# Sorting seven instead of five columns of edge records in each group on TensorE, with operands one group older

### Which function is being tuned?

```python
edge_index = jnp.stack([src, dst])
h = relu(layernorm(x)); x = x + L0(h, W1, b1, W2, b2, edge_index)      # two graph convolutions
h = relu(layernorm(x)); x = x + L1(h, edge_index, edge_attr_2, ...)    # edge messages, softmax by dst
h = relu(layernorm(x)); x = x + L2(h, src, dst, ...)                   # three attention layers
h = relu(layernorm(x)); x = x + L3(h, edge_index, ...)                 # one attention layer with loops
```

### Which lines change?

Seven columns are sorted in each group instead of five, so 147 columns instead of 105, and 245 are scattered. TensorE sorts in group n what ScalarE made in group n - 2, not n - 1, and two sets of operands are left for the end. The second set of weighted and one-hot operands lies in the buffer of `x` after the first layer norm has read it, and `x` is loaded again during the convolutions; the bias is added from the seventh block on instead of the fourth.

```diff
-SORT = 5
+SORT = 7
 SORTED = SORT * (G - 8 + 1)
 SCATTERED = T - SORTED
 VALUES = 9
+PER_J = -(-SORT * VALUES // GT)
...
+        x16 = nodes[0][:].rearrange("p b f -> p (b f)").bitcast(BF16)
...
-        weighted = [... for r in (room16, zeros16)]
-        tile_hot = [room16[:, ONE + v * SORT * TILES:ONE + (v + 1) * SORT * TILES]... for v in range(2)]
-        spot_hot = [zeros16[:, ONE + v * SORT * P:ONE + (v + 1) * SORT * P]... for v in range(2)]
+        weighted = [... for r in (room16, x16)]
+        tile_hot = [r[:, ONE:ONE + SORT * TILES]... for r in (room16, x16)]
+        spot_hot = [zeros16[:, v * SORT * P:(v + 1) * SORT * P]... for v in range(2)]
...
-            def turn(i, sorting=False):
+            def turn(i, sorted_from=SLOTS):
                 for u in range(SLOTS):
                     n = i * SLOTS + u
+                    sorting = u >= sorted_from
...
                     if sorting:
-                        sort_operands(i * SLOTS + (u - 7))
+                        sort_operands(i * SLOTS + (u - 8))
...
                             if sorting:
-                                sort_some(u, 4 * j, 4 * j + 4)
+                                sort_some(u + 1, PER_J * j, PER_J * j + PER_J)
...
-            with pe.Fori(2, CELL_TURNS) as i:
-                turn(i, sorting=True)
-            sort_operands(G - 8 + 1)
-            sort_some(0, 0, SORT * VALUES)
+            turn(2, sorted_from=1)
+            with pe.Fori(3, CELL_TURNS) as i:
+                turn(i, sorted_from=0)
+            for m in range(G - 8, G - 8 + 2):
+                sort_operands(m)
+                sort_some(m + 1, 0, SORT * VALUES)
...
                 if c == CS:
+                    full = (NB - 1) * P
+                    sync.dma_start(x[:, 0:NB - 1, :], rows_of(a["x"][0:full, :])).then_inc(x_in, 16)
+                    sync.wait_ge(x_padded, 1)
+                    sync.dma_start(x[0:N - full, NB - 1, :], a["x"][full:N, :]).then_inc(x_in, 16)
...
+            dve.memset(x[:, NB - 1, :], 0.0).then_inc(x_padded, 1)
...
-                if 4 <= k < 4 + NG:
-                    add_bias(k - 4)
+                if 7 <= k < 7 + NG:
+                    if k == 7:
+                        dve.wait_ge(x_in, 32)
+                    add_bias(k - 7)
```

More of the change, by code:

```diff
@@ L380, in adjacency @@
         tile16 = s.sb("tile16", [P, TILES], F16)
+        x16 = nodes[0][:].rearrange("p b f -> p (b f)").bitcast(BF16)
         room16, zeros16 = room[:].rearrange("p b f -> p (b f)").bitcast(BF16), zeros[:].bitcast(BF16)
         ONE = SORT * VALUES * P
-        weighted = [r[:, 0:ONE].rearrange("p (k c q) -> p k c q", k=SORT, c=VALUES) for r in (room16, zeros16)]
-        tile_hot = [room16[:, ONE + v * SORT * TILES:ONE + (v + 1) * SORT * TILES].rearrange("p (k j) -> p k j", k=SORT) for v in range(2)]
-        spot_hot = [zeros16[:, ONE + v * SORT * P:ONE + (v + 1) * SORT * P].rearrange("p (k q) -> p k q", k=SORT) for v in range(2)]
+        weighted = [r[:, 0:ONE].rearrange("p (k c q) -> p k c q", k=SORT, c=VALUES) for r in (room16, x16)]
+        tile_hot = [r[:, ONE:ONE + SORT * TILES].rearrange("p (k j) -> p k j", k=SORT) for r in (room16, x16)]
+        spot_hot = [zeros16[:, v * SORT * P:(v + 1) * SORT * P].rearrange("p (k q) -> p k q", k=SORT) for v in range(2)]
         ordered = room[:].rearrange("p b f -> p (b f)")[:, 0:4 * TILES]
@@ L920, in convolutions_to_messages @@
         ps_f, ps_x, ps_h, ps_r = (s.ps(n, [P, 512]) for n in ("ps_f", "ps_x", "ps_h", "ps_r"))
+        x_in, x_padded = s.sem("x_in"), s.sem("x_padded")
         col_in = [s.sem(f"col_in{u}") for u in range(CS)]
```

### What does the profiler show before the change?

The page is one execution under the profiler, slowest core; times in us unless marked ns, Lnnn a source line. Parts: engine busy times, 40 slices in busy tenths (PEclk is TensorE's granted clock), DMA queues, the critical chain, the costliest instruction groups (busy, mean ns, idle before and its releaser), DMA issues. The chain is left out here.

```text
span 4016.6 us, 76142 instructions
## 1 busy us (share of the span) xinstructions
PE 2849.1 (71%) x28039; PEld 2418.0 (60%) x28039; DVE 3345.2 (83%) x5900; ACT 2714.2 (68%) x5630; POOL 1330.1 (33%) x1112
## 2 busy tenths in 40 slices
PE   4224445439951565654699996999969999779997
PEld 3112323225631343332699985999949999569997
DVE  8987676737523888877999998999989999899998
ACT  5137676730212555442899986999959999689997
POOL 2777888877776777750000000000000000000000
PEclk7556767669975767776899998999989999889999
DMA  8222222229611222221021210221111212102122
GB/s 322 28 28 29 37 29 38 10 11 244 173 40 51 55 54 54 54 42 41 9 83 47 64 58 22 60 72 54 49 42 50 68 54 64 45 20 71 49 64 66
DMA packets 328346, 246.45 MB, mean 61 GB/s; under 512 B 83505, under 2 KB 316211, under 8 KB 326963
## 3 DMA queue, kind: packets, MB, share of 16 engines
q1 hardware_dynamic: 248770, 212.01, 17.5%
q0 software_dynamic: 78944, 29.73, 7.7%
q10 hardware_dynamic: 272, 0.13, 0.0%
HBM read 213.46 MB, written 28.32 MB: 60 GB/s over the span
## 5 line engine op out<-in xcount | busy, mean ns | idle before, releaser
L478 POOL DMA_INDIRECT table<-adj_value,adj_cell x392 | 623.8, 1591 | 212.5 <-issue 212.5
L837 DVE TENSOR_SCALAR_CACHE_REDUCE adj_same<-adj_rows,adj_key 128x1792 bf16<-128x1792 f32 (+1 forms) x392 | 457.7, 1209 | 95.0 <-PE adj_ps_c L569 82.2
L1249 POOL DMA_INDIRECT l_row<-node_rows,l_rec x416 | 416.9, 1002 | 134.2 <-issue 126.5
L1800 PE MATMUL g3a_ps<-g_parts,g3a_pos 128*128 128x195 bf16 x2500 | 428.4, 248 | 38.1 <-DVE g3a_side L1906 36.9
L1800 PE MATMUL g0a_ps<-g_parts,g0a_pos 128*128 128x195 bf16 x2500 | 428.3, 248 | 35.9 <-DVE g0a_side L1906 34.5
L1800 PE MATMUL g1a_ps<-g_parts,g1a_pos 128*128 128x195 bf16 x2500 | 428.2, 248 | 35.4 <-DVE g1a_side L1906 34.0
L1800 PE MATMUL g2a_ps<-g_parts,g2a_pos 128*128 128x195 bf16 x2500 | 428.1, 248 | 35.5 <-DVE g2a_side L1906 34.0
L1262 PE MATMUL l_ps<-l_value,l_hot 128*128 128x260 f32 x832 | 319.4, 541 | 168.6 <-DVE l_acc L1430 96.7
L569 PE MATMUL adj_ps_c<-adj_pair,adj_same 128*128 128x2 bf16 x2940 | 130.1, 165 | 425.5 <-DVE adj_same L837 177.3
L1802 PE MATMUL g3a_ps<-g_parts,g3a_side 128*128 128x195 bf16 x2500 | 428.2, 248 | 0.0
L1802 PE MATMUL g0a_ps<-g_parts,g0a_side 128*128 128x195 bf16 x2500 | 428.1, 248 | 0.0
(11 more groups left out here) (440 smaller groups left out, 7134.1 us busy)
## 6 DMA issues: line engine op xcount, KB each, us to landing
gcn_cols<-table SPq DMA_DIRECT2D x24, 1600.0 KB
g_cols<-table SPq DMA_DIRECT2D x32, 1024.0 KB, 5.4
adj_rows<-key_rows SPq DMA_DIRECT2D x28, 896.0 KB
table<-zeros SPq DMA_DIRECT2D x8, 2512.5 KB, 21.7
g_cols<-table SPq DMA_DIRECT2D x16, 1152.0 KB, 5.9
g_cols<-table SPq DMA_DIRECT2D x24, 768.0 KB, 4.7
g_er<-er_rows SPq DMA_DIRECT2D x64, 256.0 KB, 3.5
g_cols<-table SPq DMA_DIRECT2D x12, 864.0 KB, 5.1
```

The costliest lines, as they stand in the source:

```text
L478: pool.indirect_dma_start(out=table.rearrange("(w o) -> w o", o=1), out_offset=bass.IndirectOffsetOnAxis(cell[:, u, k:k + 1], 0), in_=valu ...
L837: dve.tensor_scalar(same[:, r * GT + j:(r + 1) * GT, :].rearrange("p k q -> p (k q)"), rows[:, u, j * P:GT * P], key[:, bass.ds(n * GT + j ...
L1249: pool.indirect_dma_start(out=row[:, u, k, :], out_offset=None, in_=node_rows, in_offset=bass.IndirectOffsetOnAxis(rec[:, j, 0:1].bitcast( ...
L1800: pe.matmul(bank[:, 0:HW], pos[:, slot, b - b0, j * P:(j + 1) * P], parts[:, b, 0, k, :], start=(b == 0), stop=False, skip_group_check=True)
```

### What were the times without the change?

| what | before |
| --- | --- |
| time, median of 3 runs | 4020.05 us (4018.05 to 4020.9) |
| time of the profiled execution | 4018.64 us |
| its span | 4016.6 us |
| TensorE matmul busy | 2849.1 us (71%) |
| VectorE busy | 3345.2 us (83%) |
| ScalarE busy | 2714.2 us (68%) |
| GpSimd busy | 1330.1 us (33%) |
| scatters of records on GpSimd | 287, first at 342.7 us, last at 1228.3 us |
| adds to the table on GpSimd | 392, mean 1591 ns |

### Faster or slower?

Faster: a run takes 1.1% less time than it did.

The changed kernel takes 3974.69 us (median of 4 runs, 3970.75 to 3979.53) against 4019.05 us before (4 runs, 4016.75 to 4020.9): ratio 0.9888, 95% interval 0.9873 to 0.9904. The change makes the kernel 44 us faster; 50 us were forecast.

A forecast was written before the change was run, and what follows sets the result against it. GpSimd was taken to bound the adjacency stage and its scatters to set the edge layer's start; 54 us saved less 4 us for the second load gave 50 us, so 3970 us, range 3958 to 3996 us.

The forecast's parts named there:

- the first term: End of the convolutions: 42 fewer GpSimd scatters at 1.28 us each start the edge layer 54 us earlier.
- the second term: Convolutions: the second load of x, 13.6 us, stalls TensorE, moving their end near 1172 us; 4 us off the gain.
- GpSimd still bounds the adjacency stage: Adjacency stage: GpSimd needs 28.6 us a group, the other engines an estimated 26 to 29 us.
- The last two sorts: End of the adjacency stage: the final double sort fits, barely, before GpSimd's end at 896 us.
- ScalarE's weights grow to 18.6 us: Adjacency stage: ScalarE's weights grow from 13.3 to about 18.6 us a group.
- TensorE at its low clock: Adjacency stage: 35 us a group, 20 groups lose 128 us, about 4073 us in all; chance of slower 0.07.

### Why was the prediction right, and where it was not?

The forecast of 50 us was a sum of two terms: 42 scatters that fall away at 1.28 us each, 54 us, less 4 us for what the second load of `x` would show. The mechanism of the first term is what the runs showed. That the total came near the measured 44 us is partly luck: the second term was not there, and two losses that were there, 11.3 us together, were in no term.

**Where the gain comes from: right.** The argument was that GpSimd's scatters of records, which run on behind the convolutions, set the start of the edge layer, and that 42 fewer of them pull it forward. With five columns and all the rest of the change the kernel took 4020.21 us against 4019.45 us before (ratio 0.9997, 0.9987 to 1.0007): without fewer scatters there is no gain. The 42 scatters that GpSimd no longer does are the main cause of the 44 us. From GpSimd's first scatter inside the convolutions to the end of its last took 326.8 us before and 268.2 us after, 58.6 us less. The 54 us that were forecast (42 x 1.28 us) are 53 us of that (42 x 1.26 us), since the idle time from which the 1.28 us were read held one stop of 2.95 us; the rest is that GpSimd stood idle for 4.12 us once instead of for 6.86 and 2.95 us, at places where the profile names no releaser. The first of these stops is 4.12 to 6.86 us long in the traces of the six kernels, so its part of the gain need not come from the change. The first three lines are of the kernel before, the last two of the changed one (start us, us, instruction, idle before it):

```profile
902.47 1.41 POOL L139 DMA_INDIRECT records<-rec,place  x1 [6.60 <-issue]
...
1057.68 0.96 POOL L139 DMA_INDIRECT records<-rec,place  x1 [6.86 <-issue]
...
1203.04 0.96 POOL L139 DMA_INDIRECT records<-rec,place  x1 [2.95 <-issue]
```

```profile
908.21 0.96 POOL L140 DMA_INDIRECT records<-rec,place  x1 [6.60 <-issue]
...
1060.53 0.96 POOL L140 DMA_INDIRECT records<-rec,place  x1 [4.12 <-issue]
```

The Trainium skill (Perfetto Trace Analysis, "DMA Optimizations") names a bottleneck where the engine that issues DMAs looks busy with slices, as opposed to actual DMA time. The trace agrees with that picture: in the last 69 us of the scatters of the kernel before GpSimd was busy for 50.5 us, with a DMA share of 0.04. The row is of the kernel before, busy us of TensorE, its weight loads, VectorE, ScalarE and GpSimd in that stretch, then clock, DMA share and GB/s.

```profile
1160.00:1229.00 69.00, 0.00 (x0) 0.00 (x0) 0.15 (x1) 0.00 (x0) 50.49 (x53) 0.50 0.04 7
```

**GpSimd still bounds the adjacency stage: right.** The forecast put the other engines at 26 to 29 us a group against GpSimd's 28.6 us. Once VectorE had run ahead of GpSimd it waited for it (43.6 us in 7 waits from 400 to 860 us, the first at 612.66 us). GpSimd itself took 29.1 us a group, 29.0 us before (the mean of 19 groups, from its first scatter of all to the first one behind the last group: 345.91 to 899.35 us, and 342.75 to 893.60 us before). The groups before that first wait show what the other engines can do: VectorE began its cells at 312.33 us and, eleven groups later, at 587.22 us, 25.0 us a group, a little less than was forecast. It is the older operands that make this so. With seven columns and the operands of the group just before, a group took 37.5 us, TensorE waited 21 us of it for ScalarE, GpSimd waited over 8 us of it, and the kernel took 4126.33 us. The last two sorts, which were to fit barely ahead of GpSimd's end, were done by 823 us, 78 us ahead of it, since the engines that do them had run ahead. So the change needs both parts: the columns bring the gain, the older operands keep them from costing more than they bring.

**ScalarE's weights grow to 18.6 us: right, 18.50 us.** 63 activations of 128 elements are 294 ns each, as 45 were. The Trainium skill (VectorE: DVE Perf Modes, "The TRN2 errata — SBUF-src ops pay a fixed extra latency per instruction") has 224 cycles and one for each element at 1.2 GHz for ScalarE, an estimate of 293 ns for 128 elements, and the trace agrees with its 294 ns.

**The 4 us taken off for the second load: wrong in its mechanism.** The forecast let the second load of `x`, 13.6 us of data, stall TensorE and delay the convolutions from 1160 to near 1172 us, where they would end with the scatters. They did end at 1173.4 us, but by luck: they began 6.0 us later (907.48 instead of 901.49 us) and took 7.3 us longer, of which the load costs 5.3 us (260.7 us without it instead of 266.0 us). And they held nothing: without the second load the kernel took 3975.97 us, the same as the 3974.69 us with it. The step that failed is that the load would show in the time.

**What kept the gain at 47.3 us in the trace instead of 58.6 us** was in no term of the sum. The first 5.7 us: GpSimd began its scatters inside the convolutions at 908.21 instead of 902.47 us. 3.2 us of that are there already when it does its first scatter of all (345.91 against 342.75 us); the changed kernel with five columns had 2.4 us of it too, so that much need not come from the two more columns. The rest builds up over the next 19 groups, 0.14 us in each. The other 5.6 us: after its last scatter GpSimd took 8.13 us to its next instruction, where it took 2.58 us before. 326.8 - 268.2 - 5.7 - 5.6 = 47.3 us.

**The side on which it could have lost** was told as TensorE at its low clock, which didn't come about: the granted clock, a mean of its two levels (0.5 is 1.2 GHz, 1.0 is 2.4 GHz), was 0.66 to 0.70 in the four stretches of 100 us from 400 to 800 us before and 0.78 to 0.82 after, with TensorE's pauses of 15 us gone. The 35 us a group that this rival was priced with came from no row. The way to lose that the runs showed is ScalarE's weights in TensorE's path, at 37.5 us a group with the clock where it was before (0.66 to 0.70), and the change avoids it.

**How much is left:** with eight columns the scatters ended another 27.4 us earlier, but the kernel took 3968.95 us, about 6 us less. The convolutions then hold the edge layer: VectorE's memset follows their last copy by 4.50 us, while GpSimd stands 27.31 us. With eight columns the way on is through the convolutions.

### What carries over to other kernels?

Before work is taken off an engine that ends a stage last, read how far behind it the next one ends: that gap (here 72.8 us of idle VectorE) caps the gain, and a step past it brings little. Read it again after the change: here the convolutions came to end 13.3 us later, and the eighth column, which took another 27.4 us off the scatters, brought about 6 us. A handover that is one round older costs a buffer and frees two engines from each other; it brings time only where that chain is the bound, but it can be what lets the bounding engine shed work. A stage's own end doesn't prove that it holds the next one: two ends 3 us apart were told from each other only by moving each alone.

### What was not expected of the hardware?

After the last scatter of the convolutions GpSimd's next instruction came after 8.13 us in all three kernels with 245 scatters (the changed one, the one without the second load, the one with the operands of the group just before) and after 2.58 us in both with 287. No packet moved on any DMA queue from 1178 to 1184 us in the changed kernel, and the profile names only GpSimd's own queue. With 287 scatters GpSimd had also stopped for 2.95 us, ahead of the last 21, which it didn't do with 245. In all six traces its first stop in the run of scatters behind the adjacency stage came after exactly 113 of them (4.12 to 6.86 us long, differing from trace to trace), and in both traces with more than 226 the second came after another 113 (2.95 and 2.97 us). What it does in these pauses is not shown, and nothing was run to find out. Nor is it settled why GpSimd reached its first scatter 2 to 5 us later in all the changed kernels: their traces have it at 345.0 to 347.6 us, that of the kernel before at 342.75 us, one trace each.
